# Two groups of heads share one 32x32-block turn and one full-row output projection in a conditioned attention block

**Profile.** The page is one execution under the profiler, slowest core; times in us unless marked ns, Lnnn a source line. Parts: engine busy times, 40 slices in busy tenths (PEclk is TensorE's granted clock), DMA queues, the critical chain, the costliest instruction groups (busy, mean ns, idle before and its releaser), DMA issues.

```text
span 611.6 us, 8331 instructions
## 1 busy us (share of the span) xinstructions
PE 538.2 (88%) x2715; PEld 302.5 (49%) x2715; DVE 365.2 (60%) x645; ACT 250.1 (41%) x440; POOL 133.5 (22%) x120
## 2 busy tenths in 40 slices
PE   4999358378999889999999899999899999988896
PEld 4666246211344467733346576334366753224684
DVE  2444238286785667777864677776737777822322
ACT  1546340312664341265752311756513137672311
POOL 1211340440222012232311123224011220010231
PEclk9999767565999999999999899999998999999799
DMA  9996344920002950010139200100490001000001
GB/s 324 382 375 235 80 163 154 243 69 1 1 9 89 260 109 2 1 36 1 52 112 257 43 0 1 35 1 1 168 238 5 1 0 35 2 0 1 0 1 34
DMA packets 43015, 53.81 MB, mean 88 GB/s; under 512 B 5809, under 2 KB 40369, under 8 KB 40945
## 3 DMA queue, kind: packets, MB, share of 16 engines
q1 hardware_dynamic: 42416, 52.74, 29.0%
q0 software_dynamic: 576, 0.79, 0.6%
HBM read 37.62 MB, written 15.73 MB: 87 GB/s over the span
## 4 chain that ended last, share of the span: by engine, by line
PE 73%; DVE 11%; DMA 5%; issue 4%; ACT 3%; SPq 2%; POOL 1%; DVEq 0%; POOLq 0%; ACTq 0%
PE ps L668 10%; PE ps L643 10%; PE ps L742 9%; PE ps L658 8%; PE ps L747 5%; PE ps L492 5%; PE ps L724 4%; DVE negmax L1020 3%; PE ps L503 3%; PE ps L728 2%; ACT probs L841 2%; PE ps L702 2%; PE ps L624 2%; PE ps L713 1%; PE ps L678 1%
## 5 line engine op out<-in xcount | busy, mean ns | idle before, releaser
L1020 DVE TENSOR_REDUCE negmax<-ps 128x1 f32<-128x512 f32 x256 | 163.2, 684 | 59.7 <-PE ps L643 58.1
L841 ACT ACTIVATE probs<-ps 128x512 f32<-128x512 f32 x256 | 140.3, 597 | 108.8 <-PE ps L658 107.8
L643 PE MATMUL ps<-kst,qst 96*128 96x512 bf16 x256 | 98.4, 413 | 15.7 <-DMA kst<-qk_scr 9.2
L658 PE MATMUL ps<-qst,kst 98*128 98x512 bf16 x256 | 92.4, 391 | 7.0 <-ACT probs L841 4.6
L668 PE MATMUL ps<-probs,vaug 128*32 128x512 f32 x512 | 69.1, 612 | 3.8 <-ACT probs L841 3.8
L1207 POOL TENSOR_TENSOR acts<-act,acts 128x512 fp32r<-128x512 f32 x32 | 41.1, 1286 | 128.4 <-DVE acts L1096 128.4
L854 ACT ACTIVATE sg<-ps 128x512 f32<-128x512 f32 x32 | 19.1, 598 | 111.7 <-PE ps L747 111.7
L658 PEld LDWEIGHTS ps<-qst,kst 98*128 98x128 bf16 x256 | 23.4, 98 | 80.9 <-ACT probs L841 65.6
L643 PEld LDWEIGHTS ps<-kst,qst 96*128 96x128 bf16 x256 | 22.5, 100 | 61.5 <-DVE negmax L1020 36.5
L742 PE MATMUL ps<-ys,gw 128*128 128x512 f32 x128 | 40.4, 436 | 6.0 <-ACT ys L833 6.0
L1094 DVE TENSOR_TENSOR act<-ps,sg 128x512 f32<-128x512 f32 x32 | 22.1, 692 | 36.4 <-PE ps L747 36.4
(11 more groups left out here) (154 smaller groups left out, 706.8 us busy)
## 6 DMA issues: line engine op xcount, KB each, us to landing
dd_in<-in_L_cond_Wdd SPq DMA_DIRECT2D x8, 1024.0 KB, 7.3
dd_in<-in_L_cond_Wdu SPq DMA_DIRECT2D x8, 1024.0 KB, 7.2
qst<-qk_scr SPq DMA_DIRECT2D x8, 768.0 KB, 8.2
kst<-qk_scr SPq DMA_DIRECT2D x8, 768.0 KB, 10.2
qk_scr<-qs SPq DMA_DIRECT2D x8, 384.0 KB, 2.6
qk_scr<-ks SPq DMA_DIRECT2D x8, 384.0 KB, 2.6
xnat<-in_x SPq DMA_DIRECT2D x4, 512.0 KB, 5.7
qk_scr<-qs SPq DMA_DIRECT2D x8, 256.0 KB, 2.9
```

The source lines that it names most:

```text
L643: pe.matmul(ps[:, bank, :], qst[0:KMAX, h, t * P:(t + 1) * P], kst[0:KMAX, h, :], start=True, stop=True).then_inc(max_ready, 1)
L658: pe.matmul(ps[:, 4 + t % 2, :], kst[0:KALL, 4 * g + j, kt * P:(kt + 1) * P], qst[0:KALL, 4 * g + j, :], start=True, stop=True).then_inc(s ...
L841: nc.scalar.activation(probs[:, s % NPR, j, :], ps[:, 4 + t % 2, :], ACT.Exp, scale=SCALE).then_inc(exp_done, 1)
L1020: nc.vector.tensor_reduce(negmax[:, h, t:t + 1], ps[:, bank, :], AX_X, ALU.max, negate=True).then_inc(max_read, 1)
```

**Old kernel.**

| what | value |
|---|---|
| time, median of 3 executions | 612.66 us (611.47 to 614.11) |
| the profiled execution: its own time, its span | 613.37 us, 611.6 us |
| TensorE matmuls (PE) busy | 538.2 us, 88% of the span |
| VectorE (DVE) busy | 365.2 us, 60% |
| ScalarE (ACT) busy | 250.1 us, 41% |
| GpSimd (POOL) busy | 133.5 us, 22% |
| chain of waits: PE, DVE, DMA, issue, ACT | 73%, 11%, 5%, 4%, 3% |
| one row maximum on VectorE | 0.68 us, 256 of them |
| one exponential on ScalarE | 0.60 us, 256 of them |

**Task.**

```python
down = relu(einsum('bld,bnd->bln', x, Wd + dWd[b]) + bd)        # dWd, dWu come from cond[b]
x = x + einsum('bln,bdn->bld', down, Wu + dWu[b]) + bu
h = gamma_a[b] * x * rsqrt(mean(x * x) + 1e-6) + beta_a[b]
q, k, v = (split_heads(h @ W.T) for W in (W_q, W_k, W_v))       # 16 heads of 16
attn = softmax(0.25 * einsum('bnqd,bnkd->bnqk', q, k))
x = x + alpha_a[b] * (merge_heads(einsum('bnqk,bnkd->bnqd', attn, v)) @ W_o.T)
h = gamma_f[b] * x * rsqrt(mean(x * x) + 1e-6) + beta_f[b]
out = x + alpha_f[b] * ((silu(h @ gate_w.T) * (h @ hidden_w.T)) @ out_w.T + out_b)
```

**Change tried.** The V product of a group in PSUM is turned by one VectorE instruction that transposes 32x32 blocks: queries come to the partitions, and the 16 outputs and the denominator of a head stand side by side. A reciprocal and one product normalise them. Two groups fill the two 16-column halves of a tile, and a second block transpose brings them back with all 128 rows in use. The output projection thus has 2 chunks in place of 4, and its weights are reordered by four GpSimd copies in place of the padding (one round of weight turns fewer in the prologue). `den` and `rec`, the transposes on TensorE, are gone, and with them PSUM bank 6 is free: the scores rotate through three banks, and the FFN output moves from banks 6 and 7 to 3 and 7. In `MID` the V products of the next sequence move in between the two chunks of the projection, and the first 5 entries of the row maxima stand where the V products were. 34 maxima in place of 30 are found ahead of the steps. The projections of the next sequence start one to two half steps earlier.

```diff
-        wo = place("wo", [P, 2, G, D], F32R)
+        wo = place("wo", [P, 2, DC, D], F32R)
...
-        rden = place("rden", [P, NT, 4])
-        rden_rows = place("rden_rows", [P, NT, 4, 32])
+        rden = place("rden", [P, L // 32])
+        ut = place("ut", [P, L // 32, 32])
+        un = place("un", [P, L // 32, 32])
         u = place("u", [P, L])
         xb = place("xb", [P, DC, L])
         os_at = end_of[0]
-        os_ = place("os_", [P, 2, G, L], F32R)
+        os_ = place("os_", [P, 2, DC, L], F32R)
+        end_of[0] = os_at + 16384
 
         act = place("act", [P, 2, L], at=os_at)
...
-        wo_pad = place("wo_pad", [P, DC, G, 4, 32])
+        wo_turned = place("wo_turned", [P, DC, DC, 4, 2, DH])
...
-        late = ["q", "k", "o0", "o1"] + [f"{w}{k}{half}" for w in "gh" for k in range(DC) for half in range(2)]
+        late = ["q", "k", "o"] + [f"{w}{k}{half}" for w in "gh" for k in range(DC) for half in range(2)]
...
-                return [(wo_pad[:, m, 2 * int(g[1]) + i, :, :].rearrange("p j r -> p (j r)"), i * D + m * P)
-                        for i in range(2) for m in range(DC)]
+                return [(wo_turned[:, m, i].rearrange("p j q d -> p (j q d)"), i * D + m * P) for i in range(DC) for m in range(DC)]
...
+        FFN_BANK = (3, 7)
...
-        LEAD, UNITS, STEPS = 30, 4, 4 * G
+        LEAD, UNITS, STEPS = 34, 4, 4 * G
...
-        FIRST_SOME = (2, 1, 1)
+        FIRST_SOME = (2, 2, 1, 1, 1)
...
-                  13: ["squares"], 15: ["sum"], 16: ["rroot"], 18: ["rows"], 19: ["scale"], 20: ["affine"], 21: ["split"],
-                  23: ["q"], 24: ["qsplit"], 25: ["k"], 27: ["ksplit"]}
-        for g, halves in enumerate(((8, 9, 10, 12, 14), (16, 17, 18, 19, 20), (24, 25, 26, 27, 28))):
-            for h, name in zip(halves, ("ucopy", "den", "recip", "rec", "oscale")):
-                at = IN_ATT.setdefault(h, [])
-                at.insert(1 if at == ["squares"] else 0, f"{name}{g}")
-        MID = ["bank_left", "ucopy3", "outp0", "den3", "recip3", "outp1", "rec3", "oscale3", "outp2", "outp3", "va0", "va1",
-               "xtwo", "vcopy0", "back_sum", "va2", "va3", "back_rows", "vcopy1", "back_low", "before0", "gate0", "before1",
-               "hid0", "before2"]
+                  13: ["squares"], 15: ["sum"], 16: ["rroot"], 17: ["rows"], 18: ["scale", "affine"], 19: ["split"],
+                  21: ["q"], 22: ["qsplit"], 23: ["k"], 25: ["ksplit"]}
+        for g in range(G - 1):
+            IN_ATT.setdefault(8 * g + 8, []).insert(0, f"uturn{g}")
+            IN_ATT.setdefault(8 * g + 9, []).insert(0, f"unorm{g}")
+        MID = ["bank_left", "uturn3", "outp0", "unorm3", "va0", "va1", "va2", "va3", "outp1", "vcopy0", "vcopy1", "xtwo", "before0",
+               "back_sum", "before1", "back_rows", "before2", "back_low", "gate0", "before3", "hid0", "before4"]
         for f in range(1, FC):
-            MID += [f"gate{f}", f"before{2 * f + 1}", f"hid{f}", f"before{2 * f + 2}"]
+            MID += [f"gate{f}", f"before{2 * f + 3}", f"hid{f}", f"before{2 * f + 4}"]
         MID += ["ffn_out", "step0", "result", "step1"]
         FRONT = ["xT", "xcopy", "xsplit", "late0", "late1", "late2", "late3", "down", "relu", "late4", "up", "resid", "squares",
                  "late5", "sum", "rroot", "late6", "rows", "scale", "affine", "split", "late7",
-                 "q", "qsplit", "k", "ksplit", "va0", "va1", "va2", "va3", "vcopy0", "vcopy1", "late8", "late9", "late10", "late11"]
+                 "q", "qsplit", "k", "ksplit", "va0", "va1", "va2", "va3", "vcopy0", "vcopy1", "late8", "late9", "late10"]
 
 
         TURNED = next(i for i in range(NBEF) if ("turn", 0) in BEFORE[i]) + 1
-        FRONT += ["before0", "late12", "before1", "late13", "before2", "late14", "before3", "late15"]
...
-                    if t >= 2:
-                        pe.wait_ge(exp_done, 64 * b + t - 1)
-                    pe.matmul(ps[:, 4 + t % 2, :], kst[0:KALL, 4 * g + j, kt * P:(kt + 1) * P], qst[0:KALL, 4 * g + j, :],
+                    if t >= 3:
+                        pe.wait_ge(exp_done, 64 * b + t - 2)
+                    pe.matmul(ps[:, 4 + t % 3, :], kst[0:KALL, 4 * g + j, kt * P:(kt + 1) * P], qst[0:KALL, 4 * g + j, :],
...
-                        pe.wait_ge(u_copied, G * b + g)
+                        pe.wait_ge(u_turned, G * b + g)
...
-                def s_den(b, g):
-
-                    pe.wait_ge(u_copied, G * b + g + 1)
-                    if g >= 1:
-                        pe.wait_ge(o_scaled, G * b + g)
-                    for t in range(NT):
-                        mm = pe.transpose(ps[:, 6, t * P:(t + 1) * P], u[:, t * P:(t + 1) * P], ident[:])
-                    mm.then_inc(den_ready, 1)
-
-                def s_rec(b, g):
-
-                    pe.wait_ge(rden_spread, G * b + g + 1)
-                    for t in range(NT):
-                        mm = pe.transpose(ps[:, 6, t * P:(t + 1) * P], rden_rows[:, t, :, :].rearrange("p j r -> p (j r)"), ident[:])
-                    mm.then_inc(rec_ready, 1)
-
-                def s_outp(b, g):
-                    pe.wait_ge(o_hi, G * b + g + 1)
-                    if g == G - 1:
-
-                        for m in range(DC):
-                            for pw, pd in ((0, 0), (1, 0), (0, 1)):
-                                if m == 0 and pd == 1:
-                                    pe.wait_ge(o_lo, G * b + g + 1)
-                                mm = pe.matmul(ps[:, 2 + m, :], wo[:, pw, g, m * P:(m + 1) * P], os_[:, pd, g, :],
-                                               start=False, stop=(pd == 1))
-                            mm.then_inc(wo_ready, 1)
-                        return
+                def s_outp(b, c):
+                    pe.wait_ge(o_hi, DC * b + c + 1)
                     for m in range(DC):
                         for pw in range(2):
-                            pe.matmul(ps[:, 2 + m, :], wo[:, pw, g, m * P:(m + 1) * P], os_[:, 0, g, :],
-                                      start=(g == 0 and pw == 0), stop=False)
-                    pe.wait_ge(o_lo, G * b + g + 1)
+                            pe.matmul(ps[:, 2 + m, :], wo[:, pw, c, m * P:(m + 1) * P], os_[:, 0, c, :],
+                                      start=(c == 0 and pw == 0), stop=False)
+                    pe.wait_ge(o_lo, DC * b + c + 1)
                     for m in range(DC):
-                        mm = pe.matmul(ps[:, 2 + m, :], wo[:, 0, g, m * P:(m + 1) * P], os_[:, 1, g, :],
-                                       start=False, stop=False)
+                        mm = pe.matmul(ps[:, 2 + m, :], wo[:, 0, c, m * P:(m + 1) * P], os_[:, 1, c, :],
+                                       start=False, stop=(c == DC - 1))
+                        if c == DC - 1:
+                            mm.then_inc(wo_ready, 1)
...
-                            pe.matmul(ps[:, 6 + m, :], ow[:, pw, f, m * P:(m + 1) * P], acts[:, 0, f % 2, :],
+                            pe.matmul(ps[:, FFN_BANK[m], :], ow[:, pw, f, m * P:(m + 1) * P], acts[:, 0, f % 2, :],
...
+                def first_scores(f, first, s):
+
+                    if s == 0:
+                        pe.wait_ge(late_read, len(late))
+                    step(f, s, found=())
+
...
-                    nc.scalar.activation(probs[:, s % NPR, j, :], ps[:, 4 + t % 2, :], ACT.Exp, scale=SCALE).then_inc(exp_done, 1)
-
-                def u_copy(b, g):
-
-                    sc.wait_ge(pv_done, STEPS * b + 4 * g + 4)
-                    if g >= 1:
-                        sc.wait_ge(o_lo, G * b + g)
-                    nc.scalar.copy(u[:], ps[:, 7, :]).then_inc(u_copied, 1)
+                    nc.scalar.activation(probs[:, s % NPR, j, :], ps[:, 4 + t % 3, :], ACT.Exp, scale=SCALE).then_inc(exp_done, 1)
...
-                def s_recip(b, g):
-                    dve.wait_ge(den_ready, G * b + g + 1)
-                    src = ps[:, 6, :].rearrange("p (t j r) -> p t j r", t=NT, j=4)[:, :, :, DH]
-                    nc.vector.reciprocal(rden[:], src).then_inc(rden_ready, 1)
-                    dve.wait_ge(rden_ready, G * b + g + 1)
-                    nc.vector.tensor_copy(rden_rows[:], rden[:].unsqueeze(3).broadcast_to([P, NT, 4, 32])).then_inc(rden_spread, 1)
-
-                def s_oscale(b, g):
-                    dve.wait_ge(rec_ready, G * b + g + 1)
-                    nc.vector.tensor_tensor(u[:], u[:], ps[:, 6, :], ALU.mult).then_inc(o_scaled, 1)
-                    dve.wait_ge(o_scaled, G * b + g + 1)
-                    nc.vector.tensor_copy(os_[:, 0, g, :], u[:]).then_inc(o_hi, 1)
-                    if g == G - 1:
-
-                        dve.wait_ge(o_hi, G * b + g + 1)
-                        nc.vector.tensor_tensor(os_[:, 1, g, :], u[:], os_[:, 0, g, :], ALU.subtract).then_inc(o_lo, 1)
+                def s_uturn(b, g):
+
+                    dve.wait_ge(pv_done, STEPS * b + 4 * g + 4)
+                    if g % 2:
```

(76 more changed lines are left out.)

**Predicted.** TensorE was taken to bound the kernel where the change acts. Gains of 3.75, 2 and about 1 us, summed as 6.5 us x 4 = 26 us, less about 3 us and plus 1 us in the prologue, gave 588 us, between 576 and 603.

**After the run.** About level: a run takes 0.42% less time than it did.

The changed kernel takes 610.29 us (median of 20 executions) beside 612.77 us for the kernel before (also 20): a ratio of 0.9958, 95% interval 0.9938 to 0.9978. That is a gain of 0.4%, about 2.5 us, where 24.7 us were forecast.

A forecast was written before the change was run, and what follows sets the result against it.

The forecast's parts named there:

- the transposes of three groups leave the chain, 3.75 us a sequence: Attention steps: TensorE transposes of three groups gone, 3 x (0.66 + 0.59) = 3.75 us gained a sequence.
- The busy share (16.55 of 17.10 us): Steps with row maxima: TensorE busy 16.55 of 17.10 us, VectorE 15.11, so TensorE was said to bound them.
- 2 us a sequence: Steps: four maxima fewer and a third score bank use some of TensorE's 2.8 us idle in the last 27.60.
- About 1 us a sequence: Between attention and FFN: the gain left after projection and transposes shrink and V products move in.
- near 10: Serial chain of sums, root, rows and scaling: 10.45 us before, stays near 10 us without the V products.
- The prologue lost 4.8 us in place of 2: Prologue: four more maxima take back about 3 us, one turn of weights fewer gives 1 us.
- The strongest way to the other side: Earlier first maxima wait for K stack: TensorE stands 5 us in three sequences, block transposes cost 2 us a group; 618 us.
- VectorE's block turns cost what was estimated: VectorE: six block transposes taken at the 0.7 us of a maximum, its total work about as before.
- the direction: Whole kernel: chance 0.92 for faster by over 0.5%, 0.04 for within it, 0.04 for slower.

**Why the prediction was wrong.**

The change made the kernel 0.4% faster (612.77 to 610.29 us), and 588 us had been forecast. The main cause: the transposes that the change takes off TensorE lay where TensorE's work did not set the time, so the attention steps gained 11.1 us where 23 us were counted; taking three quarters of those transposes out of the kernel before made it only 1.7 us faster, where 11 us follow from the prediction. The rest went in the stage behind attention, where the clock fell, and in the prologue.

1. **The step that failed first: "the transposes of three groups leave the chain, 3.75 us a sequence".** The stretch of the steps that holds nearly all the row maxima took 24.47 us before and 24.50 us after, with 0.93 us less work on TensorE. The busy share (16.55 of 17.10 us) and the chain of waits had been read as a proof that TensorE bounds them. But TensorE and VectorE take turns there over two PSUM banks: TensorE writes the scores of a maximum to one, VectorE reduces them, and only then is the bank free. In the steps of one sequence TensorE's weight loads waited 2.7 us for such a bank before and 5.9 us after, with four maxima fewer, so part of the time that TensorE got free became waiting. With three of every four of these transposes taken out of the kernel before, and nothing else, it took 1.7 us less (ratio 0.9972, 0.9941 to 1.0003, which does not exclude that nothing was gained), the steps 0.4 to 0.6 us a sequence less, where 2.8 us a sequence follow from the step. That the two banks are the reason in these steps is argued from the waits, since no run gave the maxima a third bank; that the transposes were nearly free there is shown.

2. **The third score bank was the part of the change that paid.** With two banks put back the changed kernel took 617.40 us, 1.4% more; a step without maxima or another stage takes 2.56 us with three and 2.89 us with two. In the steps that is 6.0 us of the 11.1 us gained. "2 us a sequence" for the bank together with four maxima fewer was of the right kind, and larger than the 1.1 us that the bank gave where a next sequence is woven in (2.6 us in the last, where none is). A new wait of 1.45 us stands in the trace: the block turn of group 1 is in VectorE's list ahead of the mean that the root and the rows of the next sequence's scaling need. What it costs is not shown.

3. **"About 1 us a sequence" between attention and FFN was nothing.** From the output projection to the first gate product of the FFN the stage took 14.83 us before and 14.84 to 15.21 us after in the first three sequences. The projection with its transposes shrank from 7.0 to 3.1 us, but 3.3 us of V products moved from under the serial chain (squares, sums, root, rows and scaling) to the front of it, and the chain behind was 7.75 us long, not "near 10": the 10.45 us read before ended at 224.06 us, while the first gate product had started at 221.36 us. In the last sequence, which has no V products of a next one, the stage did fall, from 14.67 to 12.72 us. With two of the four V products placed behind the projection's second chunk, in the gap before the sums (and the first maxima behind the sums), the stage took 12.6 to 13.2 us and the kernel 604.47 us, 5.6 us less than the changed kernel by their ratios to the kernel before (0.9867 and 0.9958).

4. **Not in the prediction at all: the clock.** With the V products gone from the chain TensorE had gaps of up to 1.5 us in a row of short pieces, and the granted clock fell to 0.50, the lower of its levels (1.2 GHz), for about 10, 7, 10 and 10 us in the four sequences, in the first until 5 us into the FFN, in which TensorE is busy nearly throughout. Before the change it had fallen too, but for about 0, 3, 3 and 7 us; the first FFN ran at 1.00 and the second at 0.96. Thirteen matmuls of no use for each sequence, put into the gaps, cut the low stretches to about 3, 7, 3 and 3 us and made the kernel 6.2 us faster than the changed one by their ratios to the kernel before (0.9857, 0.9830 to 0.9883, beside 0.9958); it took 602.16 us; the three sequences with the shorter stretches gained 1.6 to 2.5 us each, the other one nothing. That the V products alone brought the longer stretches is not shown: with two of them back behind the second chunk the clock was low for about 10 us again in the first sequence. The Trainium skill, TensorE: Matmul & The Clock Gate, Part 1, says that a clock gate passes half of the pulses or all of them, by how busy the engine has lately been; the granted clock of 0.50 and the fillers' gain agree with it.

5. **The prologue lost 4.8 us in place of 2.** Four more maxima were foreseen. But one round of weight turns fewer shifted all that follow by one place in TensorE's list, and the round that waits for the gate weights came to stand ahead of the adapter's first product: that product started at 79.03 us in place of 73.51. With the rounds shifted back by one place the kernel took 605.86 us, 3.3 us less than the changed one by the same ratios (0.9904 beside 0.9958).

6. **The strongest way to the other side** was a wait of 5 us a sequence for the transfer of the K stack, which the first maxima need. It came, at 1.5, 1.1 and 1.6 us in the first three sequences, in a gap in which the chain waits for the squares: the sums began 3.80 us behind the projection's second chunk, and as late in a run in which the maxima stood behind the sums and did not wait.

The sum has a slip too: 3.75, 2 and 1 us a sequence are 6.75 and not 6.5, which is 1 us in four sequences and does not matter here. What holds of the prediction: VectorE's block turns cost what was estimated (0.71 us beside 0.7), and the direction. What stays open: how the 5.1 us of the steps that are not the bank's divide among the transposes, the four maxima fewer and the earlier projections.

**What to carry to other kernels.**

A high busy share of an engine does not say that work taken off it comes back as time: look at what the engine waits for between its pieces (here a bank that VectorE had to free, 2.7 us of waits in the steps before and 5.9 us after), and take a part of the work out in a trial before counting on it. Independent work that lies under a serial chain fills gaps that cost nothing, and filled gaps can keep TensorE's clock up (thirteen matmuls of no use did so here for three sequences of four, two V products did not in the first); before moving such work out, count what will be left in the gaps. When a list of stages is shortened by one, look at each wait that moves up by one place, and take the bounds of a stage from the first instruction of the next, not from a late one on the chain.

**What the runs showed that was not expected.**

Adding 52 matmuls that nobody reads made the changed kernel 1.0% faster (0.9857 beside 0.9958). In the first sequence its clock fell although no gap of TensorE in that stretch was longer than 1.53 us: it was at 1.00 until 218 us and at 0.50 from 219 us on, behind a stretch in which TensorE was busy 7.59 of 9.12 us.
